# The first shared FFN in three F32R passes over split operands, and the expert weights in one load per group

### What does this kernel compute?

```python
scores = xf @ gate_w.T                     # 8 experts
ew, ei = jax.lax.top_k(scores, TOP_K)      # TOP_K = 2
ew = jax.nn.softmax(ew, axis=-1)
...
shared = jax.nn.silu(xf @ sh_gate.T) * (xf @ sh_up.T) @ sh_down.T   # 512 -> 512 -> 512
sgate = jax.nn.sigmoid(xf @ se_gate_w.T)
return (routed + sgate * shared).reshape(Bb, Tt, Cc)
```

### What does the change do?

The stage's large matmuls (projections, outputs) and the logits are each computed as three F32R matmuls: high by high, high by low, low by high. ScalarE casts each operand to F32R for the high part, and VectorE subtracts that from the F32 value for the low part: once for the weights, which are first loaded into the tail of the experts' buffer `w13`, and in every group for the transposed rows and the hidden tiles. The logits are computed transposed, with the routing weights padded to 128 columns as the stationary operand and all 512 tokens moving; ScalarE copies them out, and four small F32 matmuls against the identity turn them back, after the first projection pair. VectorE's order in a group begins with the first hidden tile, then the choice of experts, the second hidden tile, and the norm of the next group. The loads of the experts' gate and up weights no longer stand ahead of the groups: one expert's pair is loaded in each group. The buffer of the second attention's weights, `w_p`, is allocated later.

```diff
-        w_g, w_u, w_d = (w_p[:, :, C * j:C * (j + 1)] for j in range(3))
-        w_route = sb("b_wroute", [P, CC, E1 + 1])
+        w_raw = [w13[:, CC * (E1 - 1 - j):CC * (E1 - j), :] for j in range(3)]
+        w_h, w_l = ([sb(f"b_w_{n}{j}", [P, CC, C], F32R) for j in range(3)] for n in "hl")
+        wr_h, wr_l = (sb(f"b_wr_{n}", [P, CC, P], F32R) for n in "hl")
+        w_route = sb("b_wroute", [P, CC, P])
...
-        xnT = sb("b_xnT", [P, CC, GROUP * P])
-        hT = sb("b_hT", [P, HSC1, GROUP * P])
+        xnT_h, xnT_l = (sb(f"b_xnT_{n}", [P, CC, GROUP * P], F32R) for n in "hl")
+        hT_h, hT_l = (sb(f"b_hT_{n}", [P, HSC1, GROUP * P], F32R) for n in "hl")
...
+        lgT = ps("b_lgT", [P, GROUP * P])
+        routing = ps("b_routing", [P, 512])
+        lg = routing[:, 0:GROUP * (E1 + 1)].rearrange("p (i e) -> p i e", i=GROUP)
+        cnt = routing[:, 256:256 + (GROUP + 1) * E1].rearrange("p (i e) -> p i e", i=GROUP + 1)
...
-            sp.dma_start(w_route[:], gate_w.rearrange("(c p) e -> p c e", p=P)).then_inc(w_loaded, 16)
-            for dst, src in ((w_g, sh_gate), (w_u, sh_up), (w_d, sh_down)):
-                sp.dma_start(dst[:], src.rearrange("(c p) o -> p c o", p=P)).then_inc(w_loaded, 16)
+            sp.dma_start(w_route[:, :, 0:E1 + 1], gate_w.rearrange("(c p) e -> p c e", p=P)).then_inc(route_loaded, 16)
+            for j, src in enumerate((sh_gate, sh_up, sh_down)):
+                sp.dma_start(w_raw[j], src.rearrange("(c p) o -> p c o", p=P)).then_inc(w_loaded[j], 16)
...
-            for e in range(E1):
+            def load_expert(e):
                 for k, src in enumerate((w_gate, w_up)):
                     sp.dma_start(w13[:, CC * e:CC * (e + 1), H1 * k:H1 * (k + 1)],
                                  src[e].rearrange("(c p) f -> p c f", p=P)).then_inc(before, 16)
             for g in range(GROUPS):
+                if g == 1:
+                    sp.wait_ge(w_split, 4)
                 sp.wait_ge(xn_ready, g + 1)
                 sp.dma_start(group_rows(xs[0:TOKENS, :], g), xn[:]).then_inc(xn_stored, 16)
                 if g > 0:
+                    load_expert(g - 1)
                     store_x(g - 1)
                     if g - 1 + X_GROUPS < GROUPS:
                         sp.wait_ge(x_stored, 16 * g)
                         load_x(g - 1 + X_GROUPS)
+            load_expert(GROUPS - 1)
...
+            def thrice(out, lh, ll, rh, rl, start, stop):
+                pe.matmul(out, lh, rh, start=start, stop=False)
+                pe.matmul(out, lh, rl, start=False, stop=False)
+                return pe.matmul(out, ll, rh, start=False, stop=stop)
...
-            def group(g, last):
+            def route(g):
+                pe.wait_ge(lgT_taken, g)
+                for c in range(CC):
+                    ins = thrice(lgT[:], wr_h[:, c, :], wr_l[:, c, :], xnT_h[:, c, :], xnT_l[:, c, :], c == 0, c == CC - 1)
+                ins.then_inc(lgT_full, 1)
+            def route_back(g):
+                pe.wait_ge(lgT_taken, g + 1)
+                pe.wait_ge(slots_ready, g)
+                for i in range(GROUP):
+                    ins = pe.matmul(lg[:, i, :], logits_T[:, P * i:P * (i + 1)], ident[:, 0:E1 + 1], start=True, stop=True,
+                                    skip_group_check=True)
+                ins.then_inc(lg_full, 1)
+            def group(g, first, last):
                 for k in range(2):
                     pe.wait_ge(pj_taken[k], g * (PJ // 2) + 2)
-                pe.wait_ge(chosen_ready, g)
-                for i in range(GROUP):
-                    for c in range(CC):
-                        ins = pe.matmul(lg[:, i, :], xnT[:, c, P * i:P * (i + 1)], w_route[:, c, :],
-                                        start=(c == 0), stop=(c == CC - 1))
-                ins.then_inc(lg_full, 1)
+                if first:
+                    pe.wait_ge(w_split, 1)
+                route(g)
                 for f in range(HSC1):
                     pe.wait_ge(h_ready, g * HSC1 + max(f - 1, 0))
-                    for k, w in ((0, w_g), (1, w_u)):
+                    for k in range(2):
+                        if first and f == 0:
+                            pe.wait_ge(w_split, k + 2)
                         for c in range(CC):
-                            ins = pe.matmul(up[:, 2 * (f % 2) + k, :], w[:, c, P * f:P * (f + 1)], xnT[:, c, :],
-                                            start=(c == 0), stop=(c == CC - 1))
+                            cols = slice(P * f, P * (f + 1))
+                            ins = thrice(up[:, 2 * (f % 2) + k, :], w_h[k][:, c, cols], w_l[k][:, c, cols], xnT_h[:, c, :],
+                                         xnT_l[:, c, :], c == 0, c == CC - 1)
                     ins.then_inc(up_full, 1)
+                    if f == 0:
+                        route_back(g)
...
                     transposes(g + 1, False)
-                pe.wait_ge(h_ready, (g + 1) * HSC1)
+                if first:
+                    pe.wait_ge(w_split, 4)
+                pe.wait_ge(h_split, (g + 1) * HSC1)
                 for i in range(GROUP):
                     bank_free((0 if last else 4) + i, g)
+                    cols = slice(P * i, P * (i + 1))
                     for f in range(HSC1):
-                        ins = pe.matmul(pj[:, i % 2, :], hT[:, f, P * i:P * (i + 1)], w_d[:, f, :],
-                                        start=(f == 0), stop=(f == HSC1 - 1))
+                        ins = thrice(pj[:, i % 2, :], hT_h[:, f, cols], hT_l[:, f, cols], w_h[2][:, f, :], w_l[2][:, f, :],
+                                     f == 0, f == HSC1 - 1)
...
-            def take_xnT(c, n):
+            def take_x(c, n):
                 act.wait_ge(pj_full, n)
-                nc.scalar.copy(xnT[:, c, :], pj[:, c % 2, :]).then_inc(pj_taken[c % 2], 1)
+                nc.scalar.copy(xnT_h[:, c, :], pj[:, c % 2, :]).then_inc(x_high, 1)
             def group(g, last):
-                act.wait_ge(gap_ready, g + 1)
-                nc.scalar.activation(gates[:], gap[:], ACT.Sigmoid).then_inc(gates_ready, 1)
-                if not last:
-                    root(g + 1)
+                act.wait_ge(lgT_full, g + 1)
+                nc.scalar.copy(logits_T, lgT[:]).then_inc(lgT_taken, 1)
                 for f in range(HSC1):
                     act.wait_ge(up_full, g * HSC1 + f + 1)
-                    act.wait_ge(h_ready, g * HSC1 + max(f - 1, 0))
+                    act.wait_ge(h_split, g * HSC1 + max(f - 1, 0))
                     nc.scalar.activation(sil[:, f % 2, :], up[:, 2 * (f % 2), :], ACT.Silu).then_inc(sil_ready, 1)
+                    act.wait_ge(h_ready, g * HSC1 + f + 1)
+                    if f == 0:
+                        act.wait_ge(pj_full, g * PJ + 4)
+                    nc.scalar.copy(hT_h[:, f, :], sil[:, f % 2, :]).then_inc(h_high, 1)
+                    if f == 0:
+                        act.wait_ge(gap_ready, g + 1)
+                        nc.scalar.activation(gates[:], gap[:], ACT.Sigmoid).then_inc(gates_ready, 1)
+                    if f == 1 and not last:
+                        root(g + 1)
...
+            act.wait_ge(route_loaded, 16)
+            nc.scalar.copy(wr_h[:], w_route[:]).then_inc(w_high, 1)
             for c in range(CC):
-                take_xnT(c, c + 1)
+                take_x(c, c + 1)
+            for j in range(3):
+                act.wait_ge(w_loaded[j], 16)
+                nc.scalar.copy(w_h[j][:], w_raw[j]).then_inc(w_high, 1)
...
+            def take_x(c, n):
+                dve.wait_ge(x_high, n)
+                dve.tensor_tensor(xnT_l[:, c, :], pj[:, c % 2, :], xnT_h[:, c, :].bitcast(F32), ALU.subtract)\
+                    .then_inc(pj_taken[c % 2], 1)
+            def hidden(g, f):
+                dve.wait_ge(sil_ready, g * HSC1 + f + 1)
+                dve.tensor_tensor(sil[:, f % 2, :], sil[:, f % 2, :], up[:, 2 * (f % 2) + 1, :], ALU.mult)\
+                    .then_inc(h_ready, 1)
+            def hidden_low(g, f):
+                dve.wait_ge(h_high, g * HSC1 + f + 1)
+                dve.tensor_tensor(hT_l[:, f, :], sil[:, f % 2, :], hT_h[:, f, :].bitcast(F32), ALU.subtract)\
+                    .then_inc(h_split, 1)
...
             def group(g, last):
                 steps = Steps(dve, steps_sem, g * PER_TURN + 2)
+                hidden(g, 0)
+                hidden_low(g, 0)
                 choose(g, steps)
+                hidden(g, 1)
+                hidden_low(g, 1)
                 if not last:
                     normalise(g + 1, steps, False)
-                for f in range(HSC1):
-                    dve.wait_ge(sil_ready, g * HSC1 + f + 1)
-                    dve.tensor_tensor(hT[:, f, :], sil[:, f % 2, :], up[:, 2 * (f % 2) + 1, :], ALU.mult)\
-                        .then_inc(h_ready, 1)
+                for f in range(2, HSC1):
+                    hidden(g, f)
+                    hidden_low(g, f)
+                if not last:
```

(79 more changed lines are left out.)

### Where does the old version spend its time?

How to read it: one execution, slowest core, us unless ns; L and a number is a source line. 1 busy time by engine, 2 the same in 40 slices (tenths; PEclk the granted TensorE clock), 3 DMA queues, 4 the chain that set the end, 5 groups by cost and what they waited for, 6 DMA issues and landing times. The chain is left out here.

```text
span 2948.3 us, 35893 instructions
## 1 busy us (share of the span) xinstructions
PE 2580.9 (88%) x11121; PEld 1441.3 (49%) x11122; DVE 1354.1 (46%) x2726; ACT 719.3 (24%) x1405; POOL 864.4 (29%) x1205
## 2 busy tenths in 40 slices
PE   6999999985999996999996999999559985688986
PEld 4666666653454543444443444444224443466664
DVE  5666666662223221222222588796736663122221
ACT  4555545441111110111111222222012221011110
POOL 1121121210121111455553020110007766344443
PEclk9999999997999998999998999999768886789998
DMA  2000000006222113555554010100263221599994
GB/s 100 1 29 28 28 28 28 14 15 236 57 56 73 43 43 113 106 89 90 93 88 105 15 36 29 43 29 18 66 181 90 89 75 31 137 249 259 261 249 106
DMA packets 137432, 252.61 MB, mean 86 GB/s; under 512 B 34320, under 2 KB 43536, under 8 KB 137360
## 3 DMA queue, kind: packets, MB, share of 16 engines
q1 hardware_dynamic: 79376, 120.94, 13.0%
q0 software_dynamic: 35584, 64.69, 11.9%
q10 hardware_dynamic: 22400, 66.07, 7.4%
HBM read 167.66 MB, written 83.98 MB: 85 GB/s over the span
## 5 line engine op out<-in xcount | busy, mean ns | idle before, releaser
L1487 PE MATMUL d_qkv_p<-w_p,d_xnT 128*128 128x512 f32 x736 | 331.1, 594 | 0.0
L1211 PE MATMUL c_up<-w,c_xgT 128*128 x576 | 273.5, 598 | 1.6 <-ACT c_xgT L1238 1.6
L414 ACT ACTIVATE a_w<-a_sc,a_shift 128x256 f32<-128x256 f32 (+3 forms) x512 | 228.6, 533 | 146.5 <-PE a_sc L327 141.5
L830 PE MATMUL b_up<-b_xnT,w_p 128*128 128x512 f32 x512 | 240.9, 634 | 16.1 <-DVE b_hT L1017 16.1
L1882 POOL DMA_INDIRECT table<-e_token_now,e_slot_now x192 | 207.0, 1078 | 62.5 <-issue 62.5
L1487 PEld LDWEIGHTS d_qkv_p<-w_p,d_xnT 128*128 128x128 f32 x736 | 135.7, 191 | 148.1 <-issue 148.1
L257 POOL TENSOR_TENSOR a_carrier<-a_shift 128x1 f32<-128x1 f32 x128 | 42.0, 328 | 520.7 <-ACT a_w L414 520.7
L830 PEld LDWEIGHTS b_up<-b_xnT,w_p 128*128 128x128 f32 x512 | 104.0, 205 | 146.8 <-issue 129.8
L1506 PE MATMUL d_op<-d_wo,d_aoT 128*128 128x512 f32 x256 | 124.7, 633 | 39.3 <-ACT d_aoT L1571 39.3
L1211 PEld LDWEIGHTS c_up<-w,c_xgT 128*128 128x128 f32 x576 | 104.8, 192 | 107.3 <-issue 107.2
L1196 PE MATMUL c_yp<-w,c_hT 128*128 x288 | 137.5, 600 | 6.4 <-DMA w<-in_w_down_dram 5.3
(11 more groups left out here) (278 smaller groups left out, 4897.7 us busy)
## 6 DMA issues: line engine op xcount, KB each, us to landing
wg_ring<-in_w_gate_dram ACTq DMA_DIRECT2D x56, 384.0 KB, 4.0
wu_ring<-in_w_up_dram ACTq DMA_DIRECT2D x56, 384.0 KB, 5.3
wd_ring<-in_w_down_dram ACTq DMA_DIRECT2D x56, 384.0 KB, 6.8
x<-a_xt SPq DMA_DIRECT2D x8, 1024.0 KB, 4.3
b_xt<-x SPq DMA_DIRECT2D x8, 1024.0 KB, 5.6
rows<-b_xn SPq DMA_DIRECT2D x8, 1024.0 KB, 4.2
x<-b_xt SPq DMA_DIRECT2D x8, 1024.0 KB, 6.0
d_xt<-x SPq DMA_DIRECT2D x32, 256.0 KB, 2.8
```

What stands on the lines that cost most here:

```text
L414: nc.scalar.activation(w[:, s % W_RING, r, P * kc:SEQ], sc[:, r, P * kc:SEQ], ACT.Relu, bias=shift[:], scale=ATTN_SCALE).then_inc(sc_taken, 1)
L830: ins = pe.matmul(up[:, 2 * (f % 2) + k, :], w[:, c, P * f:P * (f + 1)], xnT[:, c, :], start=(c == 0), stop=(c == CC - 1))
L1211: ins = pe.matmul(up[:, p, :], xgT[:, p, P * c:P * (c + 1)], w13[:, bass.ds(e * CC + c, 1), :].rearrange("p a f -> p (a f)"), start=(c == ...
L1487: ins = pe.matmul(qkv_p[:, j, :], xnT[:, l % 2, P * c:P * (c + 1)], w_p[:, c, C * j:C * (j + 1)], start=(c == 0), stop=(c == CC - 1))
```

### How fast was the old version?

| what | value |
|---|---|
| time, median of 3 runs | 2946.07 us (2943.84 to 2948.85) |
| the profiled execution | 2950.14 us |
| its span | 2948.3 us |
| busy over the span: TensorE, VectorE, ScalarE, GpSimd | 88%, 46%, 24%, 29% |
| TensorE busy, 750 to 1100 us | 48.56 to 48.59 us of each 50 us |
| VectorE and ScalarE busy, 900 to 950 us | 14.10 us and 8.89 us of 50 us |
| granted TensorE clock, 900 to 950 us | 0.93 |
| TensorE busy, 720 to 730 and 730 to 740 us | 2.68 us and 1.20 us of 10 us |

### Faster or slower?

New time over old: 0.9728, so faster.

The changed kernel takes 2865.93 us (median of 4 runs, 2862.64 to 2869.11) against 2944.95 us before in the same runs. The ratio is 0.9728, with a 95% interval of 0.9712 to 0.9743. That is 79 us less by the medians. The profiled execution took 2867.99 us, its span is 2865.2 us.

The account below looks back on a forecast made before the run. The prediction took TensorE's own time as the bound: seven groups at 8.9 us give 62 us, the first group 23 us, in sum 85 us, of which some 3 us may go back; forecast 2864 us, range 2848 to 2886.

Parts of the forecast that it names:

- TensorE's own time sets a group: First shared FFN, steady group: TensorE hardly waits, its parts sum to some 52.4 us, so its own time sets the end.
- The 48 large matmuls of a group: Projections and outputs: three F32R passes cost 0.70 us against 0.86 us for an F32 matmul, saving 7.5 us a group.
- The logits take 2.8 us and 0.8 us for turning them back: Logits of a group: twelve passes, 2.8 us, plus four small matmuls, 0.8 us, replace 4.8 us: 1 us less.
- Most of the 2.4 us that the low clock costs the projections come back: Projections: 27.5 us needed, not 29.9, as thin logits lower the clock; full-width logits return most of these 2.4 us.
- The exposed part of the split: Casts and subtractions mostly hide under matmuls; the pair after each transpose is exposed, about 1.1 us a group.
- A group falls from 52.4 to 43.5 us: Steady group of the first shared FFN: falls to about 43.5 us, and seven groups at 8.9 us give 62 us.
- The first group gains 23 us: First group: loses a 16.1 us wait behind the queued store, gains its own 9 us, pays 2 us for splitting weights.
- Some 3 us go back in the last group and the next stage's start: Last group and next stage's start: some 3 us of the 85 us sum may be lost again.
- The strongest way to a slower kernel: Gaps from the longer ScalarE and VectorE chain hold the clock at 0.5: about 3150 us; slower was given 0.02.

### Why was the prediction right, and which of its terms were off?

The main cause of the measured 79 us is that TensorE does the stage's large matmuls in less time: three F32R passes at 0.233 us replace an F32 matmul at 0.86 us. With the experts' loads spread over the groups and wide logits in F32, but without these passes, their split and VectorE's new order, a middle group takes 51.22 us; with them it takes 44.44 us, both at a granted clock of 1.00. Of these 6.8 us the large matmuls give 7.6 us and the logits 0.6 us, and the split takes 1.45 us back. From the stage's first logits to the next stage's first transposes the passes with their split are worth 53.9 us (425.7 to 371.8 us). In that order of adding parts, the spread loads give 17.0 us (457.0 to 440.0) and the wide logits 14.3 us (to 425.7). The sum is 85.2 us, against 83.1 us in the spans and 79 us by the medians of the runs.

I forecast 2864 us and 2865.93 us were measured. The mechanism was right; that the two numbers lie 2 us apart is partly luck. In a middle group three terms were off and cancel: the logits gave 0.6 us less than forecast, the clock 0.75 us more, and the split cost 0.35 us more. And the stage gained 85.2 us where the forecast had 85 less 3, while the medians of the whole kernel moved by only 79.0 us. Point by point:

- *TensorE's own time sets a group.* Right, for both kernels. With one of the three projection passes left out of the changed kernel it gained 25 us more. But only 2.2 of the 7.5 us a group that TensorE was freed of came through, so the chain of VectorE and ScalarE is the next bound and near.
- *The 48 large matmuls of a group (32 in the projections, 16 in the outputs) save 7.5 us.* Right: the projections, without turning the logits back, take 22.5 us after and 27.6 us with F32 matmuls at the same clock, the outputs with the loop's turn 12.5 and 15.0 us; 7.6 us together. The pitch was taken from the same kind of pass in the attention stage, 0.234 us, and came out at 0.233 us.
- *The logits take 2.8 us and 0.8 us for turning them back, in place of 4.8 us: 1 us less.* The new price was right: 2.9 and 0.8 us. The old one was too high, as it came from a group with a low clock in its logits (4.7 us at 0.75); the mean of six groups is 4.1 us, so 0.4 us are gained. At a clock of 1.00 the thin logits take only 3.6 us, no more than the new ones.
- *Most of the 2.4 us that the low clock costs the projections come back; the 43.5 us hold 1.5 of them.* The mechanism was right, and 1.5 us were too few. With wide F32 logits alone in the kernel before, the clock rose from 0.94 and 0.97 to 1.00 and the projections fell from 29.80 us in the mean to 27.55 us: 2.25 us. The group as a whole lost only 2.05 us, as wide F32 logits with their turning back take 4.3 us where the thin ones took 4.1 us.
- *The exposed part of the split is 1.1 us a group.* Mis-sized: it is 1.46 us. Without the subtractions of the transposed rows a group takes 42.98 us instead of 44.44. TensorE waits twice for a PSUM bank, 0.96 and 0.81 us, where before it waited 0.24 and 0.19 us for ScalarE alone; so it is the subtraction that is exposed, and the cast costs what the copy before it did.
- *A group falls from 52.4 to 43.5 us, 8.9 us.* The difference was right, 53.27 to 44.45 is 8.8 us: 7.6 of the large matmuls, 0.4 of the logits and 2.25 of the clock in the projections, less 1.45 for the split. Both levels were about 0.9 us too low; the 1.0 us in which TensorE issues nothing at the loop's turn was left out of both.
- *The first group gains 23 us, 16.1 of them by a wait behind the store of the normalised rows, which was queued behind 8 MB of expert weights.* Too low: 26.7 us (71.6 to 44.9). The removed wait was worth more than its 16.1 us: with the loads spread alone, the kernel before gained 17.8 us in its first group. Behind the wait TensorE had worked at a granted clock of 0.50 from 738.8 to 741.7 us. And the split of the weights cost less than the 2 us I took: TensorE waited 0.3 us for a low part of a weight, and its first logits began about 1 us later, which lies ahead of the 44.9 us.
- *Some 3 us go back in the last group and the next stage's start.* Right in size: they gain 5.6 us, not 8.8. The last outputs wait 1.10 us for the last hidden tile's low part, with no transposes before them to hide it, and from the last store's issue to the next stage's loads are 13.2 us after, 10.9 before; why the latter grew wasn't tried.
- *The strongest way to a slower kernel: gaps behind the longer chain of ScalarE and VectorE hold the clock at its lower level.* It didn't occur with three passes; the clock was 1.00. With two passes in the projections its beginning shows: a wait of 3.45 us for VectorE, and a clock of 0.88 to 0.92.

The Trainium skill, FP8 and Floating Point Precision, "TensorE Precision Notes", says that true FP32 is four passes through the array. The trace agrees: an F32 matmul of 512 columns takes 0.858 us (four in the 3.43 us between the first projections and the turning back, with wide F32 logits), four times 0.214 us. The Trainium skill, TensorE: Matmul & The Clock Gate, "Back-to-back issue gap", gives the isolated gap of 512 columns as N/2.4 + 2.5 ns, 216 ns; by that three passes would be an estimated 0.65 us and a group would gain 10 us by its large matmuls. The F32R passes here take 0.233 us and the gain is 7.6 us, so the measurement decides.

### What carries over to other kernels?

Price a change of matmul type by the distance of starts in a stage of the same kernel that already has that type: 0.234 us read there was 0.233 us here, and three such passes against one F32 matmul give 18%, not a quarter. Look at the queue in order for bulk loads that stand ahead of a small store on which an engine waits: spreading 8 MB over the groups cost the middle groups nothing (51.22 us with and without, once their logits were wide) and gave 17 us. Read several periods of a loop before one of them prices a part, and read the clock beside each price: the same thin logits took 3.6 to 4.7 us. After such a gain look for the next bound: here the chain of VectorE and ScalarE allows about 2 us a group more, and the first thing to shorten is what gives a PSUM bank back behind the transposes.

### What was not expected of the hardware?

- An F32R pass of 512 columns starts 0.233 us after the last, a quarter of an F32 matmul takes 0.214 us: 9% more a pass at the same clock of 1.00. Why, no run here shows.
- Thin matmuls (9 columns) lower the clock in some groups more than in others: with the same instructions, groups took 53.8 or 52.2 us, at 0.94 or 0.97, and the logits alone 3.57 us at 1.00 or 4.68 us at 0.75. With 512 columns all middle groups took 51.22 us to within 0.01 us, though the wide form takes 0.75 us more a group than the thin one at the same clock.
- A wait costs more than its length: with the loads ahead again in the changed kernel, TensorE was idle for 9.3 us more in the first group, and the group was 13.7 us longer, at a clock of 0.50 for 12 us from the end of the long wait.
